# All eight loads and the first splits of the second filter moved to the start

### Which function is being tuned?

```python
e = stack([tbl_f[ids[:, f]] for f in range(32)], axis=1)   # (B, 32, 32)
x0, prev, outs = e, e, []
for W in (filter_0, filter_1):                             # (1, 32*m, 128), m = 32, then 128
    z = einsum('bhd,bmd->bhmd', x0, prev).reshape(b, h * m, d)
    prev = relu(einsum('bpd,pn->bnd', z, W[0]))
    outs.append(prev)
z = sum(concatenate(outs, axis=1), axis=-1)                # (B, 256)
h = concatenate([z, dense_ctx], axis=1)
h = maximum(h @ W_top1 + b_top1, 0); h = maximum(h @ W_top2 + b_top2, 0)
y = h @ W_top3
```

### Which lines change?

All eight f1 loads are issued by the sync engine right behind the constants, without a wait for chunk 0's gathers. The roundings (high parts) and subtractions (low parts) of f1 change their places in the programs: groups 0 and 1 ahead of f0's split, group 2 just behind it (ScalarE) or behind the first split of the embeddings (VectorE), groups 3 and 4 within chunk 0's first stage, 5 to 7 behind it. GpSimd subtracts group 6 in place of group 3, and VectorE subtracts group 7 at bank 6 of chunk 0. The low part of c0's first half moves ahead of two of run 1's products.

```diff
--- before.py
+++ after.py
@@ -62,9 +62,8 @@
 WARM = 20
 FIRST_WARM = 5
 KEEP_WARM = (4, 2, 1)
-F1_EARLY = 3
-F1_POOL = (3,)
-F1_AT = {4: 9, 5: 13, 6: 15, 7: 20}
+F1_POOL = (6,)
+F1_LAST_LOW = 6
 
 
 OWNER = "AADDAADADAADADAADADADADADADADAAD"
@@ -308,8 +307,6 @@
                 for twice in range(2):
                     sp.dma_start(scratch[c, twice * F:(twice + 1) * F].rearrange("f (k x) -> k f x", k=BLOCKS),
                                  emb[:, c]).then_inc(scratch_in, 16)
-                if c == 1:
-                    load_f1(F1_EARLY)
                 sp.wait_ge(scratch_in, 32 * c)
                 if c >= 2:
                     sp.wait_ge(e4_in, 16 * (c - 1))
@@ -323,18 +320,12 @@
                 for t in range(TILES0):
                     sp.dma_start(eshift[:, c % 2, t],
                                  fields(c, t * SHIFTS, [[COLS, F], [COLS, SHIFTS]])).then_inc(eshift_in[t], 16)
-                if c == 1:
-                    load_f1(F1_EARLY + 1)
                 for x in range(2):
                     sp.dma_start(e16[:, c % 2, x], fields(c, 16 * x, [[0, SHIFTS], [COLS, F]])).then_inc(e16_in, 16)
-                if c == 1:
-                    for n in range(F1_EARLY + 2, GROUPS1):
-                        load_f1(n)
 
             sp.dma_start(rows_sb[:], rows).then_inc(rows_in, 16)
             sp.dma_start(consts_raw[:], consts).then_inc(const_in, 16)
-            sp.wait_ge(gathered[0], 16 * GATHERS)
-            for n in range(F1_EARLY):
+            for n in range(GROUPS1):
                 load_f1(n)
             for c in range(1, CHUNKS):
                 spread(c)
@@ -535,9 +526,6 @@
                             round_c0(c + 2)
                         if i == ACT_KEEP + late:
                             keep_c0(c + 2)
-                        for n, at in F1_AT.items():
-                            if c == 0 and i == at:
-                                high_f1(n)
                         if c == 0 and i == 0:
                             round_c0(1)
                         if c == 0 and i == BANKS1 // 4:
@@ -564,10 +552,13 @@
             act.wait_ge(const_in, 16)
             nc.scalar.activation(rounded[:], consts_raw[:, 0:C_IDENT], ACT.Copy).then_inc(consts_ready, 1)
             nc.scalar.activation(fixed[:], consts_raw[:, C_ROW:C_ALL], ACT.Copy).then_inc(consts_ready, 1)
+            for n in range(2):
+                high_f1(n)
             act.wait_ge(f0_in, 16)
             nc.scalar.activation(f16[:], w16, ACT.Copy).then_inc(f0_hi, 1)
             act.wait_ge(f0_sum, 1)
             nc.scalar.activation(f0h[:], w0a, ACT.Copy).then_inc(f0_hi, 1)
+            high_f1(2)
             act.wait_ge(functions_in, 1)
             act.wait_ge(warmed, 1)
             act.wait_ge(gathered[0], 16 * GATHERS)
@@ -583,14 +574,14 @@
                 round_tile(0, item)
             round_16(0)
             keep_ecol(0)
-            for n in range(2):
+            for n in range(3, 5):
                 high_f1(n)
             round_tile(1, 0)
             round_c0(0)
             for item in range(1, TILES0):
                 round_tile(1, item)
             round_16(1)
-            for n in range(2, F1_EARLY + 1):
+            for n in range(5, GROUPS1):
                 high_f1(n)
             for c in range(CHUNKS):
                 iteration(c)
@@ -742,16 +733,23 @@
                             sum_z0(c + 1)
                         if i == 0 and c == 1:
                             sum_z0(1)
-                        for n, at in F1_AT.items():
-                            if c == 0 and i == at + 2 and n not in F1_POOL:
-                                low_f1(n)
+                        if c == 0 and i == F1_LAST_LOW:
+                            low_f1(GROUPS1 - 1)
                         if c == 0 and i == BANKS1 // 4 + 2:
                             sum_z0(0)
                     if c == LAST and i in LAST_FINISH:
                         finish_last(LAST_FINISH.index(i))
 
+            def low_f1(n):
+                hs = w1_group(f1_order[n])
+                dve.wait_ge(f1_hi, n + 1)
+                nc.vector.tensor_tensor(f1l[:, hs], w1_raw[:, hs], f1h[:, hs].bitcast(F32),
+                                        ALU.subtract).then_inc(f1_lo, 1)
+
             nc.vector.memset(emb_h[:].bitcast(F32), 0.0).then_inc(zeros, 1)
             nc.vector.memset(emb_l[:].bitcast(F32), 0.0).then_inc(zeros, 1)
+            for n in range(2):
+                low_f1(n)
             dve.wait_ge(f0_in, 16)
             nc.vector.tensor_tensor(w0a, w0a, w0b, ALU.add).then_inc(f0_sum, 1)
             dve.wait_ge(f0_hi, 1)
@@ -760,12 +758,6 @@
             nc.vector.memset(f16[3 * F:4 * F].bitcast(F32), 0.0).then_inc(f0_lo, 1)
             dve.wait_ge(f0_hi, 2)
             nc.vector.tensor_tensor(f0l[:], w0a, f0h[:].bitcast(F32), ALU.subtract).then_inc(f0_lo, 1)
-
-            def low_f1(n):
-                hs = w1_group(f1_order[n])
-                dve.wait_ge(f1_hi, n + 1)
-                nc.vector.tensor_tensor(f1l[:, hs], w1_raw[:, hs], f1h[:, hs].bitcast(F32),
-                                        ALU.subtract).then_inc(f1_lo, 1)
 
             dve.wait_ge(warmed, 1)
             dve.wait_ge(gathered[0], 16 * GATHERS)
@@ -779,6 +771,7 @@
                 own = (slice(k * F, (k + 1) * F), slice(k * P, (k + 1) * P))
                 nc.vector.tensor_tensor(emb_l[own], emb[k * F:(k + 1) * F, 0], emb_h[own].bitcast(F32),
                                         ALU.subtract).then_inc(first_dve, 1)
+            low_f1(2)
             for item in range(TILES0):
                 product(0, item)
             product(1, 0)
@@ -787,17 +780,18 @@
                 if item not in POOL_LO[0]:
                     sub(0, item)
             lo_16(0)
-            low_f1(0)
-            for item in range(1, TILES0):
+            low_f1(3)
+            product(1, 1)
+            low_c0(0)
+            for item in range(2, TILES0):
                 product(1, item)
-            low_c0(0)
-            low_f1(1)
+            low_f1(4)
             product_16(1)
             for item in range(TILES0):
                 if item not in POOL_LO[1]:
                     sub(1, item)
             lo_16(1)
-            low_f1(2)
+            low_f1(5)
             for c in range(CHUNKS):
                 iteration(c)
             finish_last_block()
```

### What did one profiled run look like?

The page is one execution under the profiler, slowest core; times in us unless marked ns, Lnnn a source line. Parts: engine busy times, 40 slices in busy tenths (PEclk is TensorE's granted clock), DMA queues, the critical chain, the costliest instruction groups (busy, mean ns, idle before and its releaser), DMA issues. The chain is left out here.

```text
span 244.6 us, 3833 instructions; the slowest of 8 cores (241.5 to 244.6 us)
## 1 busy us (share of the span) xinstructions
PE 232.6 (95%) x1017; PEld 182.4 (75%) x1017; DVE 218.1 (89%) x595; ACT 201.7 (82%) x679; POOL 155.1 (63%) x119
## 2 busy tenths in 40 slices
PE   7589978999999899999999999999999999999986
PEld 6366756888877667787878877788778787888775
DVE  1578999979998999989998999999998999789981
ACT  4277879899989787999889997999798979987911
POOL 4744685751794857883797369863818164988940
PEclk9999999999999999999999999999999999999999
DMA  4446957866967198647956694938790546940000
GB/s 74 99 120 189 255 130 138 198 188 160 233 150 159 38 207 204 155 99 151 258 120 131 118 264 106 192 80 227 152 196 15 106 65 121 273 94 0 0 3 0
DMA packets 19559, 33.45 MB, mean 137 GB/s; under 512 B 2385, under 2 KB 9042, under 8 KB 19538
## 3 DMA queue, kind: packets, MB, share of 16 engines
q0 software_dynamic: 7856, 15.21, 35.4%
q1 hardware_dynamic: 11538, 17.41, 23.4%
q10 hardware_dynamic: 144, 0.59, 0.8%
HBM read 17.61 MB, written 0.92 MB: 76 GB/s over the span
## 5 line engine op out<-in xcount | busy, mean ns | idle before, releaser
L681 DVE SCALAR_TENSOR_TENSOR acc_dve<-ring,ecol,acc_dve 128x128 f32<-128x128 f32 x392 | 107.7, 345 | 5.3 <-PE ring L889 2.9
L887 PE MATMUL ring<-f1l,c0h 128*128 128x512 f32 x256 | 102.7, 401 | 4.0 <-DVE f1l L767 2.2
L888 PE MATMUL ring<-f1h,c0h 128*128 128x512 f32 x256 | 100.8, 394 | 0.0
L889 PE MATMUL ring<-f1h,c0l 128*128 128x512 f32 x256 | 100.8, 394 | 0.0
L515 ACT ACTIVATE scaled_t<-ring,ecol 128x128 f32<-128x128 f32 x318 | 90.9, 412 | 7.6 <-PE ring L889 7.2
L887 PEld LDWEIGHTS ring<-f1l,c0h 128*128 128x128 f32 x256 | 48.1, 188 | 19.7 <-DVE acc_dve L681 4.1
L889 PEld LDWEIGHTS ring<-f1h,c0l 128*128 128x128 f32 x256 | 48.1, 188 | 11.2
L888 PEld LDWEIGHTS ring<-f1h,c0h 128*128 128x128 f32 x256 | 48.2, 188 | 10.3
L382 POOL DMA_DIRECT2D acc_pool<-scaled_t x30 | 31.3, 1052 | 28.3 <-ACT scaled_t L515 28.3
L350 POOL DMA_INDIRECT emb<-in_table,table_row x32 | 35.1, 1096 | 9.0 <-issue 8.7
L515 ACT ACTIVATE acc_pool<-ring,ecol 128x128 f32<-128x128 f32 x112 | 36.0, 391 | 0.1
(11 more groups left out here) (121 smaller groups left out, 230.9 us busy)
## 6 DMA issues: line engine op xcount, KB each, us to landing
acc_pool<-scaled_t POOLq DMA_DIRECT2D x18, 512.0 KB, 5.3
eshift<-scratch SPq DMA_DIRECT2D x28, 256.0 KB, 5.7
e<-scratch SPq DMA_DIRECT2D x21, 256.0 KB
acc_pool<-scaled_t POOLq DMA_DIRECT2D x12, 256.0 KB, 6.9
w_raw<-in_w SPq DMA_DIRECT2D x8, 256.0 KB, 8.0
acc_pool<-w_raw POOLq DMA_DIRECT2D x3, 512.0 KB
scratch<-emb SPq DMA_DIRECT2D x14, 64.0 KB
w_raw<-in_wt SPq DMA_DIRECT2D x1, 768.0 KB, 5.2
```

Source lines behind the costliest of these rows:

```text
L681: nc.vector.scalar_tensor_tensor(out=acc, in0=t, scalar=e, in1=acc, op0=ALU.mult, op1=ALU.add).then_inc(mac_done, 1)
L887: pe.matmul(o, ch, f1l[:, h:h + HPB], start=True, stop=False)
L888: pe.matmul(o, ch, f1h[:, h:h + HPB], start=False, stop=False)
L889: pe.matmul(o, cl, f1h[:, h:h + HPB], start=False, stop=True).then_inc(filled, 1)
```

### How long did it take before?

| what | value |
|---|---|
| time, median of 3 runs (lowest to highest) | 248.03 us (247.94 to 248.79) |
| profiled execution: span of its slowest core, core 2 (241.5 to 244.6 over the cores) | 244.6 us |
| TensorE busy | 232.6 us, 95% |
| VectorE busy | 218.1 us, 89% |
| ScalarE busy | 201.7 us, 82% |
| GpSimd busy | 155.1 us, 63% |
| granted TensorE clock, cores | 0.993 to 1.000 |
| f1 loads, issue to landing, median of 8 | 8.0 us |

### What was expected?

From the first fill at 19.92 us TensorE was taken to set the pace. 2.2 + 0.7 - 0.8 = 2.1 us, cut to 1.6 us by later stages, gave 246.4 us, range 244.8 to 248.7 us.

### What happened to the run time?

Slower: a run takes 0.99% more time than it did.

| | before | changed |
|---|---|---|
| time, median (lowest to highest) | 248.11 us (247.94 to 248.79), 4 runs | 251.05 us (250.40 to 251.81), 4 runs |
| ratio to before | 1 | 1.0099, 95% interval 1.0068 to 1.0130 |
| profiled execution: its own time | not recorded | 251.19 us |
| its spans, over the cores | 241.5 to 244.6 us | 246.0 to 249.3 us |
| granted TensorE clock, cores | 0.993 to 1.000 | 0.979 to 0.986 |

What follows compares the result with a forecast made beforehand.

Steps and rivals of the forecast that it cites:

- the term for the start: Start, before the first fill: w0 landing 1 us later and gathers losing some 0.5 us were to cost about 0.8 us.
- the two gains: Chunk 0: TensorE's 2.2 us wait for f1's low parts removed; first fill about 0.7 us sooner through an earlier c0l.
- some give-back: Stages behind, where VectorE is nearly full as well: they return part of the summed 2.1 us, leaving 1.6 us.
- the forecast one: Chunk 0's fills: three VectorE f1 subtractions and four ScalarE f1 roundings leave them, which should remove the 2.2 us wait.
- The way to the slow side that the prediction named: Start: gathers behind 2 MB of large packets arrive 4 us late, start shifts whole, 249.3 us or more; slower 0.17.

### Why was the prediction wrong?

- **The main cause of the measured outcome (1.0099 of the time before):** 2 MB of f1 issued from 1.7 us on fill the DMA engines (100% busy from 4 to 12 us), and w0 (the load that brings f0) and chunk 0's gathered rows come late: w0 at 12.2 us for 7.2, the first matmul on the embeddings at 16.4 us for 10.6 (means over the cores). With the loads alone moved, and no work on f1 moved, the kernel took 1.012 of the time before, as the whole change did (1.0099; the intervals overlap); with five of the eight loads held until w0 or the rows had landed, and all the rest of the change kept, it took 0.9997 and 0.9981. Loads at the start, not the new order of the roundings and subtractions, make the loss.
- **The step that failed:** the term for the start. Loads of f1 beside w0 and the gathers were to delay it by "about 0.8 us"; it measured 5.9 us. Two sizes in it were wrong. w0 was to land 1 us later: it landed 5.0 us later. The gathers were to lose some 0.5 us, read from chunk 1's gathers beside three loads (0.79 MB) in the kernel before, of which 0.67 MB were through by 14 us, while the last of those gathers was issued by 13.67 us: it met only their end. Chunk 0's were issued from 3.8 us on into eight loads, and their rows came 7.0 us after the last issue, for 1.6 us before. A bound would have warned: constants, w0 and f1 are 2.8 MB, at the 230 to 307 GB/s now measured 9 to 12 us (the kernel before moved 231 GB/s between 20 and 30 us), against 8.5 us between the first f1 issue (1.69 us) and the moment at which the rows were used before (10.16 us).
- **What was left out:** TensorE's clock. Its gap ahead of the first matmul on the embeddings grew to 8.8 us, the granted clock fell to half (1.2 GHz) inside it, and the matmuls that spread the embeddings took 5.3 us for 4.1. With matmuls put into the gap, the first matmul of the first bank came 1.8 us earlier, the cores' mean span was 1.2 us shorter, and the loss fell only from 1.0099 to 1.0079. The added matmuls held up the start by an estimated 0.7 us themselves, so the clock's part may be that much larger, but not the whole of the loss. The Trainium skill, "TensorE: Matmul & The Clock Gate", section on the HAM clock gate, says that the low clock is the default and activity releases it; the trace agrees, with 1.00 while matmuls ran ahead of the gap, 0.51 between 12 and 16 us, and 1.00 throughout once the gap was filled.
- **What held:** the two gains, in the trace. The 2.2 us that TensorE waited for f1's low parts went to 0; the low part of c0 (c0l) followed its high part (c0h) at once, and the stretch to the first fill, the first matmul of the first bank, became 0.7 us shorter, as forecast. Behind the first fill the kernel is 2.0 us shorter, where 2.2 less some give-back was forecast. In the 30 us from the first fill TensorE idled 0.9 us for 2.4 before (means over the cores). All five kernels with the new order show 0.9 to 1.0 us there, with five groups held back too, and with the first fill only 1.6 us later than before's. Early data alone do not give that: the old order with all loads right behind the rows showed 2.9 us on the four comparable cores (2.1 before), and took 223.5 us from first fill to end, for 223.2, though there chunk 1's rows came 3.8 us later. The reason is only partly the forecast one: with the loads alone moved TensorE idled 1.5 us, and the stretch behind the first fill was 2.6 us shorter with 1.4 us of f1 waits left; why it was that short stays open, and so does what the new order would win at a start that is not late at all.
- **The sum by stretches** (means over the cores): 5.88 + 1.29 - 0.75 - 2.03 = +4.4 us (start, spread, up to the first fill, behind it) between the two profiled executions; over more executions a core's span grew by 3.8 us and the timed medians by 2.9 us. The way to the slow side that the prediction named, gathers that come 4 us late behind f1's packets, was the right mechanism for the rows, which came some 6 us late, and was given too small a chance (0.17 for slower). It did not name w0, which came 5.0 us late and alone set the start on three of the eight cores.

The Trainium skill, "DMA: Bandwidth & Descriptors", section "Queues, rings and completion order", says that each DMA engine takes turns between the queues that have work, a packet at a time. For the two large streams the trace agrees roughly: between 8 and 10 us w0's queue sent 84 packets in 47.8% of the engines' time and f1's 112 in 46.9%. That is part of why w0's 0.59 MB took until 12 us; the other part is that w0's first packet shows only after 6.5 us, where 51 were through by 6 us in the kernel before. The gathers' small packets did worse than a turn each would let one expect: issued from 3.8 us on, 49 of 128 had gone by 12 us, where all 128 had gone by 10 us before. Why is not shown.

### What carries over to other kernels?

- A load issued early is not free for lack of a waiter: before moving one ahead, sum the bytes that will be in flight until the first critical landing, divide by the rate that the trace shows under load, and compare with the time there is. Hold back what is not needed before that landing: a wait of the issuing engine on the critical load's semaphore took the whole loss away here.
- A start delay has more in it than the delay: the longer gap in TensorE's work dropped its clock for the matmuls behind it. And a stretch that gets shorter behind a late start need not all be gain: compare idle time from the same point of the work, and check it at a start that is not late.

### What did the runs show of the hardware that was not expected?

- The gathers from GpSimd's queue hardly moved beside the queues of large packets: 49 of 128 packets by 12 us, with the DMA engines at 100%, then 91 in the next 2 us. With only three f1 groups ahead, 126 went between 8 and 10 us.
- Three of the eight f1 groups at the start were enough to delay w0: with 0.79 MB ahead of and beside it, w0 was taken up at 9.7 to 10.1 us in the mean, for 7.2 us without.
- The clock fell in lesser gaps too: in both kernels with held loads TensorE's gap was 2.7 to 5.6 us, the mean granted clock was 0.986 to 0.993, and the stretch of the spread matmuls took 5.2 to 5.6 us, as long as with gaps of 7.1 to 8.8 us in the changed kernel (5.3 us). It fell in the kernel before too, on cores 1 and 4: with gaps of 3.0 and 2.9 us the clock was 0.50 between 11.2 and 14.5 us and the stretch took 5.0 and 5.1 us, on the six cores with gaps of 1.2 to 2.4 us 3.7 to 3.8 us. So part of the clock's loss stood in the 4.1 us that the mean of before shows.
